# VectorE's program written in an order of its own, with statistics, normalization and rotation cut into single operations

## The chip, the cores and the metric

The kernel runs on the 8 cores of one Trainium2 chip. Each core has five engines that work side by side and meet only at semaphores: TensorE (PE in the profile; PEld is its weight load), VectorE (DVE), ScalarE (ACT), GpSimd (POOL) and SyncE (SP, which here only issues DMAs). Each engine executes its own list of instructions strictly in order. The metric is the device time of the slowest core in microseconds; the program is the same on all cores, and each core has its own tokens.

## The reference

One layer with attention and a feed-forward part side by side, in float32 on the host side:

```python
xn = layernorm(x)                                  # x: [2, 8192, 2048]
q, k = rope(xn @ Wq + bq, xn @ Wk + bk)            # 16 query heads, 4 key/value heads of 128
attn = softmax(causal(q @ k.T / sqrt(128))) @ v    # v = xn @ Wv + bv
x = x + (attn @ Wo + bo) + ffn(xn)                 # ffn: gate, up (5632 wide), silu, down; 8-bit weights
```

Cores 0 to 3 work on the first sequence, 4 to 7 on the second. Each core makes keys and values for all 8192 tokens of its sequence, but queries, attention and the feed-forward part only for its own 2048 tokens.

## The kernel before

The host-side function `schedule()` writes one list, `SEQ`, of everything that TensorE does up to the end of attention and the output projection. Its items are background jobs `("J", job, m0, m1)` (matmuls m0 to m1 of a job), score blocks `("S", i)` and value blocks `("AV", i)` of attention, two key tiles each, and one mark. Every engine's program is a loop over this same list: each does its share of an item when it comes to it, and waits on semaphores for the rest. After the list the feed-forward part follows in loops of its own, which the change leaves alone.

The jobs. x comes in 64 tiles of 128 tokens. `T j` transposes half a normalized tile (8 transposes; b is the half), `V`, `K`, `Q` are projections of 16 matmuls with 512 columns, over rounds of 512 tokens (16 rounds, a or r is the round) or, for Q, 4 blocks of own tokens with 16 heads each. `KN` and `QN` sum squares, `CK` and `CQ` spread a bound for the exponent's offset, `AT` transposes a finished head, `WO` is the output projection. Rounds 0 to 3 run alone, then `V` of round 4 alternates with the first `Q`, and from the seventh `Q` of block 0 on the jobs are cut into pieces between the blocks of attention. All jobs share two PSUM banks. A big job keeps one bank; the small jobs inside it and the next big job take the other. A job can start only when the job before it in its bank has been evicted.

VectorE's share, and the names that matter below:

- Evictions of `T` (L886), `V` (L911, from round 4 on), `AT` (L957), and the short reductions for `KN` (L917), `QN` (L929), `CQ` (L940). ScalarE evicts `K` and `Q` into `kb` (L1061), `V` of rounds 0 to 3, and the second half of `T` for tiles below 16. At the end of an attention unit (a head and a block of tokens) VectorE divides (L858, L862), and TensorE's first value block of the next unit waits for that.
- `ln_stats(j)`, four `bn_stats` and a `bn_aggr` (L770, L773), written right behind the eviction of `T j-2`, second half. `ln_norm(j)` (L781), behind the eviction of `T j-1`, first half.
- `rope_end()`, the rotation of a finished `K` or `Q`: two half-height products (L823, L825), a product (L827), a sum (L838) and a square for `KN`/`QN` (L848), in one run. A finished job is put on `rope_left`, and the rotation is written at the next of certain items: behind an eviction of `T`, `V` or `AT`, at the start of a `KN`, a `QN` or a unit, or at the end of the next `K` or `Q`.

So VectorE's order is fixed when the program is built, and in it each of these groups stands as one block. SyncE loads tile a+3 of x behind `ln_norm(a+1)`, and stores rotated keys behind the rotation, in the order of `SEQ` too.

Of the kernel before, what the change touches and what calls it, by code (L numbers as in the profile page):

```python
# [12 lines left out]
ALU = mybir.AluOpType  # L13
# [223 lines left out]

def ring_trigger():
# [10 lines left out]
RING_AT = ring_trigger()  # L249


def build_program():
# [129 lines left out]
    with contextlib.ExitStack() as stack:  # L382
# [108 lines left out]

        def on_scalar(job):

            return (job[0] == "V" and job[1] < 4) or (job[0] == "T" and job[1] < 16 and job[2] == 1)
# [251 lines left out]
        def vector_program(e):  # L746
            count = [0]

            def mark(ins):

                count[0] += 1
                ins.then_inc(s_seq, 1)

            def settle(e):
                e.wait_ge(s_seq, count[0])
# [10 lines left out]
            def ln_stats(j):  # L766
                i = j % 2
                x_loaded(e, j)
                for k in range(4):
                    st = e.bn_stats(out=stats[i][:, k, :], in_=xbuf[j][:, 512 * k:512 * (k + 1)])  # L770
                mark(st)
                settle(e)
                e.bn_aggr(out=mv[i][:], in_=stats[i].rearrange("p a c -> p (a c)")  # L773
                          ).then_inc(s_var, 1)
# [28 lines left out]
            ln_stats(0)  # L803
# [3 lines left out]
            rope_left = []  # L807

            def rope_end():

                if not rope_left:
                    return
                kind, a, b = job = rope_left.pop()
                src = kb[ROPE_NO[job] % 2]
                tab = ktab if kind == "K" else qtab
                if b == 0:
                    if kind == "K":
                        e.wait_ge(s_ktab, 16 * (a + 1))
                    else:
                        e.wait_ge(s_qtab, 16 * (a + 1))  # L820
                job_evicted(e, job)

                e.tensor_tensor(out=rb[0:64, :], in0=src[64:128, :], in1=tab[64:128, 512:1024],  # L823
                                op=ALU.mult)
                mark(e.tensor_tensor(out=rb[64:128, :], in0=src[0:64, :], in1=tab[0:64, 512:1024],  # L825
                                     op=ALU.mult))
                mark(e.tensor_tensor(out=t1[:], in0=src[:], in1=tab[:, 0:512], op=ALU.mult))  # L827
                if kind == "K":
                    n = 4 * a + b
                    if n >= 2:  # L830
                        e.wait_ge(s_kst[n % 2], 16 * (n // 2))
                    dest = ktst[n % 2][:]
                else:

                    job_done(e, job)
                    dest = qt[:, b * 512:(b + 1) * 512]
                settle(e)
                e.tensor_tensor(out=dest, in0=t1[:], in1=rb[:], op=ALU.add  # L838
                                ).then_inc(s_rope, 1)
                if kind == "K":  # L840
                    if a and b == 0:
                        job_done(e, ("QN", a // 4 - 1, 3) if a % 4 == 0 else ("KN", a - 1, 0))
                elif b == 0:
                    job_done(e, ("KN", 4 * a + 3, 0))
                elif b % 4 == 0:
                    job_done(e, ("QN", a, b // 4 - 1))
                roped(e, kind, a, b)
                e.tensor_tensor(out=sqb[b % 4][:], in0=dest, in1=dest, op=ALU.mult  # L848
                                ).then_inc(s_ksq if kind == "K" else s_qsq, 1)
            for x, it in enumerate(SEQ):  # L850
                if it[0] == "AV":
                    i = it[1]
                    u, p = PAIRS[i]
                    s, h = UNITS[u]
                    if p < 8 * (s + 1) - 1:
                        continue
# [12 lines left out]
                    continue  # L869
                if (it[0] == "S" and PAIRS[it[1]][1] == 0) or (  # L870
                        it[0] == "J" and it[2] == 0 and it[1][0] in ("KN", "QN")):
                    rope_end()
                if it[0] != "J" or it[3] != JOB_MM[it[1][0]]:
                    continue
# [4 lines left out]
                if kind == "T":  # L879
                    j, r = a, a // 4  # L880
                    if not on_scalar(job):
                        if r >= 2 and j % 4 == 0 and b == 0:
                            job_done(e, ("K", r - 2, 3))
                            e.wait_ge(s_own, r - 1)
                        job_done(e, job)
                        e.tensor_copy(out=xnT[r % 2][:, 8 * b:8 * b + 8,  # L886
                                                     (j % 4) * 128:(j % 4 + 1) * 128],
                                      in_=BKH[bank].rearrange("p (a c) -> p a c", a=8)
                                      ).then_inc(free, 1)
                    if b == 0 and 2 <= j + 1 < 64:  # L890
                        ln_norm(j + 1)
                    rope_end()
# [5 lines left out]
                elif kind in ("K", "Q"):  # L898
                    if kind == "K" and a == 0 and b == 0:
                        e.wait_ge(s_const, 16)  # L900

                        e.tensor_copy(out=maskb[:, :, :],
                                      in_=idm_f[:, 128:256].rearrange("p (t c) -> p t c", t=2)
                                      ).then_inc(s_prep, 1)
                    rope_end()
                    rope_left.append(job)
                elif kind == "V":
                    if not on_scalar(job):
                        job_done(e, job)
                        v_buffer_free(e, a, b)  # L910
                        e.tensor_copy(out=vst[b % 2][:, :, 0:128],  # L911
                                      in_=BK[bank].rearrange("p (g c) -> p g c", g=4)
                                      ).then_inc(free, 1)
                        rope_end()
# [28 lines left out]
                elif kind == "AT":  # L943
# [15 lines left out]
                    rope_end()  # L959
# [418 lines left out]
```

## Time and profile before

| | us |
|---|---|
| median of 3 runs (4099.95 to 4167.69) | 4105.04 |
| the profiled execution, its own time | 4100.12 |
| its span on the slowest core, core 2 | 4098.3 |
| spans of the 8 cores | 4074.1 to 4098.3 |
| mean granted TensorE clock of core 2 | 0.983 |

| engine | busy us | share of the span |
|---|---|---|
| PE | 3858.4 | 94% |
| ACT | 1486.5 | 36% |
| DVE | 1427.8 | 35% |
| POOL | 383.9 | 9% |

The busy time is an average over stages. A line of a timeline gives start, duration, engine, line of the kernel, operation, output and inputs, the number of merged instructions, and in brackets how long the engine had been idle before and what released it. A line of waits gives the waiting engine with tile and line, what released it, the total in microseconds, how often, and the longest. A line of stretches gives the stretch, its length, the busy time of the engines PE, PEld, DVE, ACT, POOL, the granted TensorE clock (1.00 is 2.4 GHz), the share of the DMA engines and GB/s.

### The profile page before, as it was taken

The page shows a single profiled execution, that of the slowest core. Times are in us where ns is not written, and L with a number is a line of the kernel's source. Part 1 is how long each engine was busy: PE and PEld are TensorE (multiplying, and loading weights), DVE is VectorE, ACT ScalarE, POOL GpSimd, SP SyncE. Part 2 cuts the span into 40 slices and gives each one's busy share as a digit, 9 for nine tenths or more (in the row PEclk, how much of TensorE's full clock was granted, in tenths as well). Part 3 has the DMA queues.
Part 4 walks back from the last instruction along what each step waited for, and adds up shares of the span by engine and source line. Part 5 has one row for each costly group of instructions (what it writes and reads, how often), then busy time and mean ns, then how long its engine had stood idle before and what let it go on. Part 6 is the DMA issues. An engine that isn't in the chain of part 4 may idle for free.

```text
span 4098.3 us, 67091 instructions; the slowest of 8 cores (4074.1 to 4098.3 us)
## 1 busy us (share of the span) xinstructions
PE 3858.4 (94%) x25236; PEld 2050.8 (50%) x25236; DVE 1427.8 (35%) x1999; ACT 1486.5 (36%) x1786; POOL 383.9 (9%) x906
## 2 busy tenths in 40 slices
PE   4867889999999999999999999999999999999998
PEld 2424445555566666666664444444444444444443
DVE  5855765665444333210111222222222222222221
ACT  3213335666777778888883001011000111100000
POOL 0002222222211111110111000000000000000000
PEclk9989999999999999999999999999999999999999
DMA  7564354334432144424425311111234111111222
GB/s 219 152 165 83 116 147 92 111 114 127 78 105 93 43 115 96 132 63 114 114 64 126 93 37 42 37 41 41 75 104 131 42 37 39 39 37 46 87 91 81
DMA packets 172586, 365.50 MB, mean 89 GB/s; under 512 B 45424, under 2 KB 74352, under 8 KB 163056
## 3 DMA queue, kind: packets, MB, share of 16 engines
q1 hardware_dynamic: 158256, 310.34, 25.4%
q0 software_dynamic: 14016, 50.87, 7.7%
q8 instruction: 210, 3.44, 0.4%
q14 instruction: 104, 0.85, 0.1%
HBM read 346.40 MB, written 65.08 MB: 100 GB/s over the span
## 4 chain that ended last, share of the span: by engine, by line
PE 82%; DVE 8%; DMA 5%; issue 3%; ACT 1%; POOL 0%; DVEq 0%; SPq 0%; ACTq 0%; POOLq 0%
PE P L1115 15%; PE P L1272 15%; PE P L1123 15%; PE P L1166 11%; PE P L1146 10%; PE P L1249 4%; PE P L1240 4%; PE P L1222 3%; PE P L1227 3%; DMA wqb<-wq_t 2%; DVE stats L770 1%; DMA xt<-x_ownT 1%; DVE rb L825 1%; DVE t L827 1%; PE P L1216 1%
## 5 line engine op out<-in xcount | busy, mean ns | idle before, releaser
L1047 ACT ACTIVATE ptb<-P,ccol 128x1024 bf16<-128x1024 f32 (+7 forms) x1280 | 1215.8, 963 | 547.1 <-PE P L1146 469.0
L1166 PE MATMUL P<-vring,ptb 128*128 128x129 bf16 x8704 | 712.6, 222 | 32.1 <-DVE attb L862 18.4
L1166 PEld LDWEIGHTS P<-vring,ptb 128*128 128x128 bf16 x8704 | 593.1, 98 | 274.1 <-issue 58.7
L1146 PE MATMUL P<-qt,kring 128*128 128x512 bf16 (+7 forms) x2560 | 672.1, 345 | 1.3 <-ACT ptb L1047 0.4
L1095 ACT ACTIVATE fgo<-P,cst_s 128x512 f32<-128x512 f32 x176 | 120.9, 687 | 1459.3 <-PE P L1115 1459.3
L1115 PE MATMUL P<-xnf,wgb 128*128 128x512 bf16 x2816 | 622.2, 379 | 1.1 <-DVE ost L966 1.0
L1123 PE MATMUL P<-xnf,wub 128*128 128x512 bf16 x2816 | 622.2, 379 | 0.0
L1272 PE MATMUL P<-gu,wdb 128*128 128x512 bf16 x2816 | 608.1, 379 | 0.0
L1115 PEld LDWEIGHTS P<-xnf,wgb 128*128 128x128 bf16 x2816 | 275.2, 98 | 333.7 <-issue 1.7
L1272 PEld LDWEIGHTS P<-gu,wdb 128*128 128x128 bf16 x2816 | 275.2, 98 | 332.6
L1123 PEld LDWEIGHTS P<-xnf,wub 128*128 128x128 bf16 x2816 | 275.1, 98 | 332.7
L987 DVE SCALAR_TENSOR_TENSOR gu<-P,cst_s,fgo 128x512 bf16<-128x512 f32 x176 | 132.1, 751 | 868.0 <-PE P L1123 868.0
L1146 PEld LDWEIGHTS P<-qt,kring 128*128 128x128 bf16 x2560 | 246.8, 98 | 251.6 <-issue 18.8
L691 POOL TENSOR_TENSOR ptb<-ptb,maskb 128x128 bf16<-128x128 bf16 x512 | 250.6, 490 | 1150.7 <-ACT ptb L1047 1058.8
L1240 PE MATMUL P<-xoT,wqb 128*128 128x512 bf16 x1024 | 292.2, 394 | 27.2 <-DMA wqb<-wq_t 21.4
L1222 PE MATMUL P<-xnT,wkb 128*128 128x512 bf16 x1024 | 291.0, 391 | 27.1 <-DVE xnT L886 14.2
L1227 PE MATMUL P<-wvb,xnT 128*128 128x512 bf16 x1024 | 281.4, 391 | 30.2 <-DVE vst L911 19.5
L1249 PE MATMUL P<-feat,wob 128*128 128x512 bf16 x1024 | 292.6, 382 | 11.9 <-DVE ost L966 10.3
L966 DVE SCALAR_TENSOR_TENSOR ost<-P,cst_s,xt 128x512 f32<-128x512 f32 x64 | 48.0, 751 | 424.6 <-PE P L1249 384.5
L800 DVE TENSOR_SCALAR wdb<-wd 128x5632 bf16<-128x5632 uint8 x32 | 99.0, 3093 | 224.6 <-DMA wd<-wd 224.6
L770 DVE BATCH_NORM_STATS2 stats<-xb 128x6 f32<-128x512 f32 x240 | 147.8, 679 | 15.9 <-DMA xb<-x_perm 15.9
L886 DVE COPY xnT<-P 128x1024 bf16<-128x1024 bf16 x112 | 76.6, 684 | 220.0 <-PE P L1216 217.8
(75 smaller groups left out, 1890.9 us busy)
## 6 DMA issues: line engine op xcount, KB each, us to landing
xb<-x_perm SPq DMA_DIRECT2D x60, 1024.0 KB, 6.5
wqb<-wq_t POOLq DMA_DIRECT2D x64, 512.0 KB, 5.9
wg<-wg SPq DMA_DIRECT2D x88, 256.0 KB, 2.6
wu<-wu SPq DMA_DIRECT2D x88, 256.0 KB, 3.0
wd<-wd SPq DMA_DIRECT2D x32, 704.0 KB, 6.3
vring<-v_scr SPq DMA_DIRECT2D x40, 516.0 KB, 7.2
kring<-kt_scr SPq DMA_DIRECT2D x40, 512.0 KB, 6.1
wob<-wo_t POOLq DMA_DIRECT2D x32, 512.0 KB, 8.0
```

The lines of the kernel that those rows point to most:

```text
L691: e.tensor_tensor(out=ptb[i % 4][:, :, 32 * em:32 * em + 64], in0=ptb[i % 4][:, :, 32 * em:32 * em + 64], in1=maskb[:, :, :], op=ALU.mult) ...
L770: st = e.bn_stats(out=stats[i][:, k, :], in_=xbuf[j][:, 512 * k:512 * (k + 1)])
L1047: e.activation(out=ptb[i % 4][:, :, c0:512], in_=SB[i % 2][:, :, c0:512], func=AF.Exp, scale=EXPS, bias=ccol[:, h:h + 1]).then_inc(s_p, 1)
L1115: gmm = e.matmul(out=BK[b0 + tc], lhsT=wgb[pp][:, dt * 128:(dt + 1) * 128], rhs=xnf[:, dt, tc * 512:(tc + 1) * 512], start=(dt == 0), stop ...
L1123: umm = e.matmul(out=BK[b0 + 2 + tc], lhsT=wub[pp][:, dt * 128:(dt + 1) * 128], rhs=xnf[:, dt, tc * 512:(tc + 1) * 512], start=(dt == 0), ...
L1146: mm = e.matmul(out=SB[i % 2][:, t, c0:512], lhsT=kring[n % NSLOT][:, kt * 128:(kt + 1) * 128], rhs=qt[:, h * 512 + c0:(h + 1) * 512], sta ...
L1166: mm = e.matmul(out=AVQ[:, qi, 0:129], lhsT=ptb[i % 4][:, t, qi * 128:(qi + 1) * 128], rhs=vring[n % NSLOT][:, kt, :], start=(p == 0 and t ...
L1222: mm = e.matmul(out=BK[bank], lhsT=wkb[:, 512 * m + b * 128:512 * m + (b + 1) * 128], rhs=xnT[a % 2][:, m, :], start=first, stop=last)
L1227: mm = e.matmul(out=BK[bank], lhsT=xnT[a % 2][:, m, b * 128:(b + 1) * 128], rhs=wvb[:, 512 * m:512 * (m + 1)], start=first, stop=last)
L1240: mm = e.matmul(out=BK[bank], lhsT=wqb[b % 2][:, m * 128:(m + 1) * 128], rhs=xoT[:, m, :], start=first, stop=last)
L1249: mm = e.matmul(out=BK[bank], lhsT=wob[wb][:, m * 128:(m + 1) * 128], rhs=feat[b][:, m, :], start=first, stop=last)
L1272: dmm = e.matmul(out=BK[2 * (o % 4) + tc], lhsT=wdb[m % 2][:, ht * 128:(ht + 1) * 128], rhs=gu[:, ht, tc * 512:(tc + 1) * 512], start=(ht ...
```

## The change

Only VectorE's program up to the end of `SEQ` is touched; TensorE, ScalarE, GpSimd and SyncE keep theirs, and VectorE executes the same operations on the same data. `ln_stats` is cut into four steps `("ST", j, k)` (the last with the aggregate), the rotation into five steps `("RO", job, k)`, and `("LN", j)` is `ln_norm`. A new host-side function `vector_order()` walks through `SEQ` with a clock: TensorE at 2300 columns per us, VectorE's operations at prices written in the code. Items that TensorE waits for (`urgent`: evictions, reductions, the division) are placed at the time at which the clock says that their matmuls end. The rest are chains with a deadline. Before an urgent item, steps are placed as long as one is `late` (a chain that must begin now to meet its deadline) or `fit` (a step that ends before the urgent item is ready), earliest deadline first; at its last allowed item a chain is written out.

```diff
+    took = {"T": 0.7, "V": 0.7, "KN": 1.0, "CK": 0.3, "QN": 0.8, "CQ": 0.3, "AT": 0.55, "WO": 0.8,
+            "K": 0.1}
+    begins = [c / 2300.0 for c in SEQ_COLS]
+    ends = begins[1:] + begins[-1:]
+    starts = {it[1]: x for x, it in enumerate(SEQ) if it[0] == "J" and it[2] == 0}
+    def urgent(it):
+        if it[0] == "AV":
+            u, p = PAIRS[it[1]]
+            return 1.3 if p == 8 * (UNITS[u][0] + 1) - 1 else 0.0
...
+        return took[it[1][0]]
+    def closes_rope(it):
+        if it[0] == "S":
+            return PAIRS[it[1]][1] == 0
+        return it[0] == "J" and (it[2] == 0 and it[1][0] in ("KN", "QN")
+                                 or it[3] == 16 and it[1][0] in ("K", "Q"))
...
+    def step(c):
+        nonlocal now
+        item, us, earliest = c[2].pop(0)
+        now = max(now, earliest) + us
+        order.append(item)
+        if not c[2]:
+            chains.remove(c)
+    for x, it in enumerate(SEQ):
+        for c in sorted(chains, key=lambda c: c[0]):
+            while c in chains and c[1] <= x:
+                step(c)
+        us = urgent(it)
+        if us:
+            while chains:
+                late = [c for c in chains if c[0] - sum(q[1] for q in c[2]) <= now]
+                fit = [c for c in chains if max(now, c[2][0][2]) + c[2][0][1] <= ends[x]]
+                if not late and not fit:
+                    break
+                step(min(late or fit, key=lambda c: c[0]))
+            now = max(now, ends[x]) + us
+            order.append(("U", x))
...
+        kind, a, b = it[1]
+        if kind == "T" and b == 0 and 2 <= a + 1 < 64:
+            x1 = starts[("T", a + 1, 0)]
+            chains.append([begins[x1] - 0.5, x1, [(("LN", a + 1), 1.4, ends[x])]])
+        elif kind == "T" and b == 1 and a + 2 < 64:
+            x1 = starts[("T", a + 1, 0)]
+            chains.append([begins[x1] - 0.5, x1, [(("ST", a + 2, k), 0.62 if k < 3 else 1.0, 0.0)
+                                                  for k in range(4)]])
+        elif kind in ("K", "Q"):
+            x1 = rope_until[x]
+            chains.append([begins[x1] - 0.3, x1, [(("RO", it[1], k), t, ends[x] + 1.2)
+                                                  for k, t in enumerate((0.7, 0.7, 0.7, 0.8, 0.5))]])
...
-            for x, it in enumerate(SEQ):
+            for item in VORDER:
+                if item[0] == "ST":
+                    ln_stats(item[1], item[2])
+                    continue
+                if item[0] == "LN":
+                    ln_norm(item[1])
+                    continue
+                if item[0] == "RO":
+                    rope(item[1], item[2])
+                    continue
+                it = SEQ[item[1]]
...
-                    if b == 0 and 2 <= j + 1 < 64:
-                        ln_norm(j + 1)
-                    rope_end()
-                    if b == 1 and j == 0:
-                        ln_stats(1)
-                        ln_norm(1)
-                    if b == 1 and j + 2 < 64:
-                        ln_stats(j + 2)
```

The five steps of `rope(job, k)` keep the waits of `rope_end()`: the table and ScalarE's eviction before step 0, the store of the buffer's last keys before step 3, the sums of squares that read the buffer before step 4.

## Rows read from the trace of the kernel before

**Rows 1.** Stretches of core 2: window, length, then busy time of each engine

```profile
60.00:230.00 170.00, 141.13 (x779) 66.05 (x778) 140.81 (x218) 47.46 (x81) 11.96 (x8) 0.93 0.53 146
230.00:380.00 150.00, 105.79 (x586) 50.73 (x584) 73.06 (x120) 35.39 (x57) 27.00 (x63) 0.85 0.62 133
380.00:640.00 260.00, 212.75 (x1547) 118.67 (x1546) 179.89 (x294) 87.71 (x146) 65.09 (x151) 0.95 0.44 120
640.00:1100.00 460.00, 433.13 (x3689) 265.91 (x3688) 252.87 (x414) 294.05 (x371) 104.29 (x242) 0.98 0.44 108
1100.00:1700.00 600.00, 574.46 (x5270) 368.20 (x5269) 218.29 (x362) 473.20 (x529) 104.13 (x248) 0.99 0.34 90
2210.00:4099.00 1889.00, 1864.63 (x8626) 842.81 (x8623) 485.38 (x462) 119.54 (x174) 7.38 (x12) 1.00 0.22 64
```

**Rows 2.** Waits of TensorE from 380 to 640 us

```profile
PE P L1230 <- DVE sqb L848: 7.9, 2, 4.5
PE P L1166 <- DVE attb L862: 4.4, 2, 3.0
PE P L1166 <- POOL ptb L691: 1.9, 1, 1.9
```

**Rows 3.** Waits of TensorE from 640 to 1100 us

```profile
PE P L1166 <- DVE attb L862: 7.1, 6, 3.4
PE P L1230 <- DVE sqb L848: 5.7, 2, 2.9
PE P L1240 <- DMA wqb<-wq_t: 4.8, 3, 2.0
PE P L1166 <- POOL ptb L691: 3.0, 7, 0.8
```

**Rows 4.** Waits of TensorE from 1100 to 1700 us

```profile
PE P L1166 <- POOL ptb L691: 6.8, 12, 1.4
PE P L1240 <- DMA wqb<-wq_t: 5.9, 2, 3.7
```

**Rows 5.** Waits of TensorE from 230 to 380 us

```profile
PE P L1227 <- DVE vst L911: 19.5, 1, 19.5
PE P L1240 <- DMA wqb<-wq_t: 10.7, 5, 3.4
```

**Rows 6.** Timeline around a late eviction of a `CQ`, 381 to 389 us

```profile
381.41 0.69 DVE L886 COPY xnT<-P 128x1024 bf16<-128x1024 bf16 x1 [3.28 <-PE P L1216]
383.16 0.17 PE L1237 MATMUL P<-dgq,ones 4*128 4x4 bf16 x1
385.88 2.46 DVE L770 BATCH_NORM_STATS2 stats<-xb 128x6 f32<-128x512 f32 x4
388.69 0.22 DVE L940 TENSOR_SCALAR csq<-P,mkb 128x4 f32<-128x4 f32 x1
389.06 1.44 PE L1222 MATMUL P<-xnT,wkb 128*128 128x512 bf16 x3 [4.97 <-DVE csq L940]
```

**Rows 7.** Timeline of one period of round 2, 122 to 131 us

```profile
122.42 0.63 DVE L886 COPY xnT<-P 128x1024 bf16<-128x1024 bf16 x1
124.74 0.69 DVE L823 TENSOR_TENSOR rb<-kb,ktab_s 64x512 f32<-64x512 f32 x1
127.75 0.43 DVE L848 TENSOR_TENSOR sqb<-ktst 128x512 bf16<-128x512 bf16 x1
127.97 0.69 ACT L1061 ACTIVATE kb<-P,cst_s 128x512 f32<-128x512 f32 x1 [0.92 <-PE P L1222]
130.84 0.63 DVE L886 COPY xnT<-P 128x1024 bf16<-128x1024 bf16 x1
```

**Rows 8.** Timeline at 135 us, GpSimd and VectorE

```profile
134.98 2.04 POOL L709 COPY xoT<-xnT 128x2048 bf16<-128x2048 bf16 x1 [37.41 <-ACT xnT L1069]
135.37 2.19 DVE L838 TENSOR_TENSOR ktst<-t,rb 128x512 bf16<-128x512 f32 x1
```

**Rows 9.** GpSimd's masking by its line: ns min/median/max

```profile
L691 POOL TENSOR_TENSOR ptb<-ptb,maskb x512: 415/426/1457, 294.6 to 2190.8; 128x128 bf16<-128x128 bf16 x171
```

More of the change, by code:

```diff
@@ L235, in ring_last_pair, with seq_columns @@
     return PAIR_NO[(16 * s + 4 * g + 3, 8 * j + 7)]
+def seq_columns():
+    total, at = 0, []
+    for it in SEQ:
+        at.append(total)
+        if it[0] == "S":
+            total += 1024
+        elif it[0] == "AV":
+            total += 1032
+        elif it[0] == "J":
+            total += (it[3] - it[2]) * (512 if JOB_MM[it[1][0]] == 16 else 128)
+    return at
+SEQ_COLS = seq_columns()
 def ring_trigger():
@@ L249, with on_scalar, vector_order @@
 RING_AT = ring_trigger()
+def on_scalar(job):
+    return (job[0] == "V" and job[1] < 4) or (job[0] == "T" and job[1] < 16 and job[2] == 1)
+def vector_order():
+    took = {"T": 0.7, "V": 0.7, "KN": 1.0, "CK": 0.3, "QN": 0.8, "CQ": 0.3, "AT": 0.55, "WO": 0.8,
[7 more added lines that the diff above has]
+            return 1.3 if p == 8 * (UNITS[u][0] + 1) - 1 else 0.0
+        if it[0] != "J" or it[3] != JOB_MM[it[1][0]] or it[1][0] == "Q" or on_scalar(it[1]):
+            return 0.0
+        if it[1][0] == "K" and it[1] != ("K", 0, 0):
+            return 0.0
+        return took[it[1][0]]
+    def closes_rope(it):
+        if it[0] == "S":
+            return PAIRS[it[1]][1] == 0
+        return it[0] == "J" and (it[2] == 0 and it[1][0] in ("KN", "QN")
+                                 or it[3] == 16 and it[1][0] in ("K", "Q"))
+    rope_until = {}
+    x1 = len(SEQ) - 1
+    for x in range(len(SEQ) - 1, -1, -1):
+        rope_until[x] = x1
+        if closes_rope(SEQ[x]):
+            x1 = x
+    order = []
+    now = 0.0
+    chains = []
+    def step(c):
[19 more added lines that the diff above has]
+            order.append(("U", x))
+        if it[0] == "J" and it[1] == ("T", 0, 1) and it[3] == 8:
+            order.extend([("ST", 1, k) for k in range(4)] + [("LN", 1)])
+        if it[0] != "J" or it[3] != JOB_MM[it[1][0]]:
+            continue
[11 more added lines that the diff above has]
+                                                  for k, t in enumerate((0.7, 0.7, 0.7, 0.8, 0.5))]])
+    for c in list(chains):
+        while c in chains:
+            step(c)
+    return order
@@ L252, in build_program @@
+VORDER = vector_order()
 def build_program():
@@ L490, in kv_stored @@
                     e.wait_ge(s_vst[i], 32 * r)
-        def on_scalar(job):
-            return (job[0] == "V" and job[1] < 4) or (job[0] == "T" and job[1] < 16 and job[2] == 1)
         LAST_JOBS = sorted(JOB_NO, key=JOB_NO.get)[-2:]
@@ L801, in cast_down @@
                                 scalar2=None, op0=ALU.add).then_inc(s_dc, 1)
-            ln_stats(0)
+            for k in range(4):
+                ln_stats(0, k)
             e.wait_ge(s_id, 16)
@@ L806, in vector_program, with rope @@
             ln_norm(0)
[L807 to L813, printed above, removed]
+            def rope(job, k):
+                kind, a, b = job
                 src = kb[ROPE_NO[job] % 2]
                 tab = ktab if kind == "K" else qtab
-                if b == 0:
-                    if kind == "K":
[L818 to L849, printed above, removed]
@@ L880, in vector_program @@
                     j, r = a, a // 4
[L881 to L889, printed above, removed]
@@ L890, in vector_program @@
-                    if b == 0 and 2 <= j + 1 < 64:
-                        ln_norm(j + 1)
-                    rope_end()
-                    if b == 1 and j == 0:
-                        ln_stats(1)
-                        ln_norm(1)
-                    if b == 1 and j + 2 < 64:
-                        ln_stats(j + 2)
[L898 to L906, printed above, removed]
-                elif kind == "V":
[L908 to L914, printed above, removed]
+                    if r >= 2 and j % 4 == 0 and b == 0:
+                        job_done(e, ("K", r - 2, 3))
+                        e.wait_ge(s_own, r - 1)
@@ new lines, in vector_program @@
+                    job_done(e, job)
+                    e.tensor_copy(out=xnT[r % 2][:, 8 * b:8 * b + 8,
+                                                 (j % 4) * 128:(j % 4 + 1) * 128],
+                                  in_=BKH[bank].rearrange("p (a c) -> p a c", a=8)
+                                  ).then_inc(free, 1)
+                elif kind == "K":
+                    e.wait_ge(s_const, 16)
+                    e.tensor_copy(out=maskb[:, :, :],
+                                  in_=idm_f[:, 128:256].rearrange("p (t c) -> p t c", t=2)
+                                  ).then_inc(s_prep, 1)
+                elif kind == "V":
+                    job_done(e, job)
+                    v_buffer_free(e, a, b)
+                    e.tensor_copy(out=vst[b % 2][:, :, 0:128],
+                                  in_=BK[bank].rearrange("p (g c) -> p g c", g=4)
+                                  ).then_inc(free, 1)
```

60 lines of the change are left out of this document (43 added, 17 removed).

## Prediction

> **What bounds the kernel now.** I read the stretches first. From 2210 us on TensorE is busy 1864.6 of 1889 us at full clock, and the change does not reach there: everything has to come from the first 2200 us. From 60 to 230 us TensorE and VectorE are both busy for about 141 of 170 us. From 380 to 640 us TensorE is busy for 212.8 of 260 us at a granted clock of 0.95, and VectorE for only 179.9; after that TensorE is nearly full, and VectorE ever emptier [rows 1]. TensorE is the bound, then, and the question is which of its waits VectorE's order makes.
>
> The waits answer that. From 380 to 640 us TensorE stands idle for 260 − 212.8 = 47.2 us, and GpSimd's masks have 1.9 of them; nearly all the rest, 45, names VectorE [rows 1, 2]. From 640 to 1100 us 26.9 us are idle; a load of `wqb` and the masks take 7.8, which leaves at most 19 for VectorE [rows 1, 3]. From 1100 to 1700 us 25.5 are idle and 12.7 are such foreign ones: at most 13 [rows 1, 4]. From 230 to 380 us 44.2 are idle, but 10.7 are `wqb` loads and 19.5 one eviction of `V`, which at that place waits for its staging buffer's store; some 14 remain [rows 1, 5]. From 60 to 230 us it is 29 [rows 1].
>
> The timeline shows what such a wait is. VectorE was idle for 3.28 us ahead of a `T` eviction at 381.41, then ran that, a whole rotation and the four statistics (from 385.88, 2.46 us), and only at 388.69 the 0.22 us of `csq`, whose matmul had ended at 383.33. TensorE lost 4.97 us, and its next three matmuls took 1.44 us, 0.48 each, where 512 columns take 0.21 at 2.4 GHz: they ran at the 1.2 GHz level [rows 6].
>
> **The change part by part.** No operation is added or removed, so the price is only in the order. I walked parts of the new planner, with its own prices and the columns of `SEQ`.
>
> *The good place.* At the `CQ` above the planner has the rotation of the last `K` as a chain from 1.2 us after that job. It puts two steps into the idle time ahead of the `T` eviction, three behind it, and the statistics, which would not fit and are not late, behind `csq`. From the durations in the trace `csq` then ends at about 381.4 + 0.7 + 2.0 + 0.2 = 384.3 instead of 388.9: 4.6 of the 4.97 us go, and some of the slow matmuls with them [rows 6].
>
> *What can't go.* `KN` and `QN` need the square at the end of the rotation of a job that ended just before; eviction 0.69 and rotation 124.74 to 128.18, that is 3.44, stand in a row whatever the order [rows 7]. I leave half of those waits: 4 of 7.9, 3 of 5.7 [rows 2, 3]. The first value block of a unit needs the division behind the last one of the unit before, 1.3 us by the planner's own price; I leave about half of that as well, 2.4 of 4.4 and 4 of 7.1 [rows 2, 3].
>
> *380 to 640 us.* 45 − 7.9 − 4.4 = 32.7 us are evictions behind a block of other work; between none and all of it goes, and as the one followed above goes nearly whole, but VectorE is 69% busy here and its steps can't all be moved, I take two thirds, 22. With the halves (4 + 2) it is 28. The clock costs up to 0.05 x 260 = 13; the share that goes with the waits, 0.6, gives 8. Together −36.
>
> *640 to 1100 us.* Of 19, 5.7 + 7.1 are the two kinds above, and 5.8 goes from them; I take 4 of the other 6. With 0.02 x 460 x 0.4 = 4 for the clock: −14, between 0 and −28.
>
> *1100 to 1700 us.* VectorE is 36% busy; 4.5 of 13, and 1 of the clock: −5.5.
>
> *60 to 380 us, the bad place.* The planner's clock falls behind in the first round. A `K` of round 0 has both halves of a tile inside it: 16 x 512 + 16 x 128 columns are 4.45 us for TensorE, but 0.7 + 1.4 + 2.86 + 3.4 = 8.36 for VectorE, 3.9 more. Rounds 1 to 3 have 8.01 against 8.36 in each of four periods and a `KN` on top, some 2 us per round. By the start of block 0's attention the clock of VectorE is about 20 us behind. There every chain is late, and a late chain goes ahead of the urgent item, whatever that costs TensorE. It recovers while only `Q` jobs run (59 us against 41 of work) and is even at about tile 22, near 370 us of the trace. So for rounds 1 to 3 the order becomes: eviction of `T`, normalization, statistics, rotation of the `K` that has just ended, next eviction of `T`. Before, that rotation was a period older. Now there is a loop: the eviction frees the bank for `K`; `K` and the half tile inside it, 9216 columns, take 3.84 us at 2.4 GHz; ScalarE evicts in 0.69; rotation 3.44; eviction 0.63. That is 8.6 with no gap, and about 9.1 with a tenth for each hand-over, against 130.84 − 122.42 = 8.42 now [rows 7]. Twelve periods at 0.2 to 0.7 are 2 to 8 us; I take 6. The same order puts rotations ahead of divisions and `AT` evictions up to 370 us: 3 more. No gain is booked here; if VectorE's 29 and 14 us of waits fell by a third the sum would be 14 better. Together +9, between −14 and +20.
>
> *What is late next.* A TensorE that runs ahead meets the next limits: loads of `wqb`, 4.8 to 10.7 us in a stretch and issued only when a `Q` has ended; ScalarE, 473 of 600 us busy from 1100 on; masks [rows 1, 3, 4, 5]. I give back a sixth of the 55.5 us gained: +9. SyncE waits for `ln_norm` before it loads the tile after next, with the stores of keys and values queued behind; a normalization now comes at most a rotation later, 3.4 us. Between 0 and 5, I take 2: the whole next period covers most of it.
>
> *The port.* At 135.37 the sum of a rotation took 2.19 us, and it ended 0.54 us after GpSimd's copy of 2.04 us, where the first product of a rotation takes 0.69 and all five operations together 3.44 [rows 7]: VectorE stood still for about 1.5 us until the copy had ended [rows 8]. GpSimd's masks take 426 ns in the median, and up to 1457 [rows 9]. The Trainium skill, page "SBUF — State Buffer", section "Who interferes with whom", says that a VectorE instruction with two SBUF inputs and a GpSimd one that reads SBUF exclude each other for the whole instruction, and all five operations of the rotation but none of the evictions are of that kind. The trace agrees (2.19 us). By that rule a rotation spread over gaps meets more masks, not fewer, and it is the third rival below.
>
> Sum: −36 − 14 − 5.5 + 9 + 9 + 2 = −35.5, taken against the profiled execution's own 4100.1: 4065. The median of the runs shown is 4105.0, 5 us higher.
>
> **The rivals.** *Full gain.* All waits on VectorE that an order can remove go, in the first 380 us too: 33 + 6 of the second stretch with its whole clock share 13, 10 + 6, 6.5, and 14 of the early 43, nothing given back: −88, 4012. For it: VectorE has room everywhere beyond 380 us. Against it: the late chains up to 370 us.
>
> *Given back.* The gain is met by VectorE's own load: from 380 to 640 us its operations are 180 us, and if TensorE ran without waits, in about 215, that is 84%, where a queue forms under any order; and by `wqb`. Then half of 36 and of 14 remains, −28 with 1100 to 1700, against +9 + 9: 4090.
>
> *The port.* Masks meet rotation steps more often. If a third of the 512 masks last 0.45 us longer and half of that reaches TensorE, it is 512 / 3 x 0.45 / 2 = 38 us, which takes the gain: 4103. Against it: in all masks cost TensorE at most 1.9 + 3.0 + 6.8 us now [rows 2, 3, 4].
>
> *Slower.* The backlog does not end at tile 22: rounds 4 to 7 have some 45 us of VectorE's work each in 50 of the planner's, so it shrinks slowly once there. Then every eviction from 380 to 640 us stands behind a rotation. There are about 32 of `T`, 16 of `V` and 13 of `AT`; with the 1.9 us that nine more matmuls of the open job cover, a rotation of 3.4 costs 1.5 each, 61 x 1.5 = 92 us, and what was to be gained is not: 4100 + 92 + 9 = 4200; with half of them 4155. It decides if the backlog is above some 3 us when the attention's `K` jobs begin.
>
> **How the numbers follow.** Partial gain, 4040 to 4090: 0.55. Full gain, 4000 to 4040: 0.14. Given back, 4085 to 4105: 0.15. Port, about 4103: 0.06. Slower, 4110 to 4200: 0.10. Two per cent is about what a measurement of this kernel can tell from no change; that is below 4023 and above 4187. Most of the full gain's lower half falls below, 0.10; the worst of the last case above, 0.04; within, 0.86. The range 4015 to 4112 leaves out about 0.07 below and 0.10 above.
>
> **What would show it.** Right: from 380 to 640 us TensorE's waits on VectorE fall from 45 to about 17 and the clock rises above 0.97; statistics stand in several pieces between evictions; rounds 1 to 3 have the rotation directly behind its eviction and take as long or longer. Wrong: waits on `xnT` or `vst` behind a rotation beyond 400 us (backlog), masks above 0.5 us in the median (port), waits on `wqb` doubled (given back), or rounds 1 to 3 shorter by over 2 us each, which would say that the loop is not there.

## The result, and the profile after

| | before | after |
|---|---|---|
| the profiled execution, its own time, us | 4100.12 | 4065.48 |
| slowest core and its span, us | core 2, 4098.3 | core 5, 4063.8 |
| span of core 2, us, and its granted clock | 4098.3, 0.983 | 4060.1, 0.986 |
| median of 5 runs each, us | 4105.04 | 4537.81 |
| ratio to the kernel before, 95% interval | | 0.992, 0.989 to 0.995 |

The median of after is no measure of the change: in three of its five runs the cores of at least one die ran at a lower granted clock (0.83 to 0.87), and these and the two longest runs of before are left out of the ratio. The ratio says 0.8% faster; between the two profiled executions it is 35 us. The interval leaves out "no change", though the gain is below the 2% that the prediction took for the least that can be told. The prediction said 4065.

The total is as predicted, but its parts are not. The stretches of core 2, to be held against [rows 1], with the same columns:

```profile
60.00:230.00 170.00, 137.29 (x776) 65.30 (x790) 137.34 (x218) 46.51 (x82) 11.67 (x9) 0.96 0.53 150
230.00:380.00 150.00, 100.19 (x585) 50.48 (x594) 73.67 (x124) 35.60 (x57) 28.72 (x64) 0.86 0.56 119
380.00:640.00 260.00, 213.72 (x1565) 122.05 (x1594) 185.81 (x305) 94.27 (x155) 69.15 (x160) 0.95 0.48 129
640.00:1100.00 460.00, 441.48 (x3800) 276.77 (x3872) 256.54 (x420) 311.07 (x386) 105.81 (x247) 0.99 0.43 108
1100.00:1700.00 600.00, 575.09 (x5285) 375.56 (x5383) 210.82 (x348) 482.68 (x536) 100.61 (x246) 1.00 0.37 100
```

From 380 to 640 us, where 36 us were to come from, TensorE is busy for 213.7 us against 212.8 and the clock is 0.95 as before. (The trace of after lacks some matmuls of core 2: 1565 stand beside 1594 weight loads. On cores 1, 3, 5 and 7, complete in both traces, TensorE is busy for 217.7 us in the mean against 215.5, which says the same.) A stretch by the clock holds other work once a kernel runs ahead, so I also set the same operation of both traces side by side: VectorE's reductions for certain `KN` and `QN`, on core 2. Each figure is how many us a kernel is ahead of the one before at that point.

| point (its time before, us) | after | e1 | e2b | e3 | e4 | e5 |
|---|---|---|---|---|---|---|
| `KN` of round 0 (111.2) | 2.1 | 1.8 | 1.0 | 7.2 | 7.1 | 1.3 |
| `KN` of round 3 (226.1) | 3.4 | 3.1 | 2.3 | 16.9 | 10.0 | 1.1 |
| `QN` of block 0, fourth (377.1) | 3.6 | 14.0 | 16.7 | 27.9 | 25.4 | 2.7 |
| `KN` of round 7 (585.5) | 18.1 | 38.2 | 32.4 | 48.8 | 46.1 | 3.3 |
| `QN` of block 1, first (639.0) | 14.1 | 38.9 | 42.3 | 46.4 | 54.0 | −12.9 |
| `QN` of block 2, third (1125.2) | 28.8 | 51.6 | 48.0 | 58.0 | 69.9 | −18.1 |
| `QN` of block 3, last (1684.0) | 37.1 | 60.1 | 57.6 | 68.4 | 80.4 | −15.3 |
| mean of 8 cores, `KN` of round 3 | 2.7 | 2.0 | 2.3 | 15.7 | 7.4 | −0.3 |
| mean of 8 cores, `QN` of block 0, fourth | 3.4 | 7.5 | 10.2 | 15.7 | 14.0 | −2.8 |
| mean of 8 cores, `QN` of block 1, first | 15.4 | 31.9 | 33.8 | 34.4 | 38.4 | −13.1 |
| mean of 8 cores, `QN` of block 3, last | 31.2 | 49.8 | 46.3 | 49.6 | 56.3 | −11.3 |

(e1 to e5 are the experiments below. The last four rows set each core against the same core of before. Core 2 is before's slowest core but not that of the others, so its gain is above the mean; single cores differ widely, at the last point from 36.9 to 80.4 in e4, so a few us on core 2 alone say little.) In the column of after the gain stands still twice: from 9.0 at 342 us to 3.6 at 377, and from 18.1 to 14.1 at the end of the second stretch. TensorE's waits from 230 to 380 us, and then from 380 to 640 us, name the reason; each line gives the total, how often, and the longest:

```profile
PE P L1316 <- DVE vst L1002: 20.0, 1, 20.0
PE P L1319 <- DVE fstg L1047: 10.1, 1, 10.1
PE P L1329 <- DMA wqb<-wq_t: 6.8, 5, 2.5
...
PE P L1333 <- DVE vst L1002: 12.3, 2, 12.0
PE P L1311 <- DVE xnT L989: 7.9, 4, 2.5
PE P L1305 <- DVE fstg L1047: 4.5, 6, 2.5
PE P L1329 <- DMA wqb<-wq_t: 3.6, 3, 1.8
PE P L1333 <- DVE xnT L989: 3.3, 3, 1.2
PE P L1311 <- DVE csq L1030: 3.2, 1, 3.2
```

The 20.0 was there before (19.5, [rows 5]); it stays in every run. The single waits of 10.1 and 12.0 us are new. `fstg` and `vst` are staging buffers that VectorE fills when it evicts an `AT` or a `V`, and SyncE stores from there. The timeline around the first:

```profile
352.44 1.33 DVE L883 TENSOR_SCALAR xnb<-xb,mv,rstd 128x2048 bf16<-128x2048 f32 x1
353.84 0.34 SPq L645 DMA_DIRECT2D xb<-x_perm  x1
354.28 0.94 SPq L572 DMA_DIRECT2D v_scr<-vst  x2
355.31 4.56 SPq L696 DMA_DIRECT2D ft_scr<-fstg  x2
...
370.78 0.48 DVE L1047 TENSOR_SCALAR fstg<-P,cst_s 128x512 bf16<-128x512 bf16 x1 [10.93 <-DMA ft_scr<-fstg]
371.52 1.86 PE L1319 MATMUL P<-sqb,onehot 128*4 128x512 bf16 x4 [10.14 <-DVE fstg L1047]
```

Read from below: TensorE waited 10.14 us for an eviction into `fstg`; VectorE had stood for 10.93 us because the buffer's last store had not landed; SyncE issued that store only at 355.31, behind a load of x at 353.84, and this load came right after a normalization (L883) that ended at 353.77. SyncE's own waits from 230 to 640 us show how long it had stood in front of that load:

```profile
SPq L644 <- DVE xnb L883: 206.0, 16, 95.6
```

The longest wait for a normalization is 95.6 us; in the whole of the kernel before it is 12.6. The normalization of tile 22 (`LN 22`) came some 95 us after SyncE had asked for it, and the stores of `AT` and `V` that stand behind the load in SyncE's list came as late. The second stall, at 604.59 on VectorE, begins the same way, with `LN 37` at 582.66; behind it, moreover, SyncE's issue of the store of `V` took 9.08 us, from 585.03.

### The profile page after: what moved, and what is told of

The parts are those of the page before. It is cut to its first block, busy times and chain, and to the rows that moved or that the text cites. A ratio compares the mean times of both kernels' runs of the same rounds, so it can differ in the third digit from the quotient of the medians.

```text
span 4063.8 us, 67091 instructions; the slowest of 8 cores (4044.7 to 4063.8 us)
## 1 busy us (share of the span) xinstructions
PE 3838.3 (94%) x25236; PEld 2047.4 (50%) x25236; DVE 1423.0 (35%) x1999; ACT 1486.5 (37%) x1786; POOL 383.0 (9%) x906
## 3 DMA queue, kind: packets, MB, share of 16 engines
q1 hardware_dynamic: 158256, 310.34, 25.4%
## 4 chain that ended last, share of the span: by engine, by line
PE 84%; DMA 6%; DVE 5%; issue 2%; ACT 1%; POOL 1%; SPq 0%; DVEq 0%; ACTq 0%; POOLq 0%
PE P L1204 15%; PE P L1361 15%; PE P L1212 15%; PE P L1255 11%; PE P L1235 10%; PE P L1338 4%; PE P L1311 4%; PE P L1329 4%; PE P L1316 3%; DMA wqb<-wq_t 2%; DMA xt<-x_ownT 2%; DVE stats L871 1%; DMA v_scr<-vst 1%; PE P L1305 1%; DMA xe<-x_perm 1%
## 5 line engine op out<-in xcount | busy, mean ns | idle before, releaser
L1316 PE MATMUL P<-wvb,xnT 128*128 128x512 bf16 x1024 | 278.9, 387 | 21.9 <-DVE vst L1002 15.3
L1311 PEld LDWEIGHTS P<-xnT,wkb 128*128 128x128 bf16 x1024 | 90.5, 99 | 101.3 <-issue 51.8
```

Source lines behind the costliest of these rows:

```text
L1311: mm = e.matmul(out=BK[bank], lhsT=wkb[:, 512 * m + b * 128:512 * m + (b + 1) * 128], rhs=xnT[a % 2][:, m, :], start=first, stop=last)
L1316: mm = e.matmul(out=BK[bank], lhsT=xnT[a % 2][:, m, b * 128:(b + 1) * 128], rhs=wvb[:, 512 * m:512 * (m + 1)], start=first, stop=last)
```

## The experiments

My theory after this: the late `LN`, through SyncE's queue, costs the two stalls, and the order of eviction and rotation in rounds 1 to 3 costs a longer period. The rivals: the stalls are only where waits that VectorE's load makes anyway show up (then the time would be lost elsewhere); and the gain comes from putting urgent items at their due time, not from the cut into single operations.

The experiments ran on three chips. The kernel before took 4093.0 us at its lowest on the chip of e1 to e4, 4097.6 on that of e2b and e5 to e7, and 4096.8 on that of e8 and e9 (4095.3 in the runs of the result). Each ratio is to the kernel before on the same chip.

**e1, `LN` directly behind its eviction.**

```diff
-            x1 = starts[("T", a + 1, 0)]
-            chains.append([begins[x1] - 0.5, x1, [(("LN", a + 1), 1.4, ends[x])]])
+            order.append(("LN", a + 1))
+            now = max(now, ends[x]) + 1.4
```

> The changed kernel with one edit: each normalization is placed directly behind the first T eviction that precedes it, as in the kernel before; statistics and rotation stay with the planner. Theory (SyncE's queue): two normalizations, of tiles 22 and 38, stand late in the new order, SyncE waits for them in front of a load of x, and the stores of AT and V behind it come late; TensorE loses 10.1 us at a QN near 370 us and 12.0 us at an AT near 605 us by that. So both waits fall below 5 us and 2 us, and the kernel takes 15 to 30 us less than the changed one: 4035 to 4050. Rival (transfers): the stores are late because the ring loads fill the DMA engines, as the 19.5 us on V before and 20.0 us after show; then both waits stay at about 10 us and the time stays near 4065. Rival (VectorE's load): the waits come from a backlog of VectorE; then they move to other evictions and the time stays within 8 us of 4065.

Measured: 4048.9 us (4093.0 before, same chip); this rests on one run, so there is no interval. On core 2 the wait of 10.1 is gone, that of 12.0 is 6.0, and the longest wait for a normalization is back at 2.2 us. SyncE's wait from 230 to 640 us:

```profile
SPq L644 <- DVE xnb L883: 9.8, 5, 2.2
```

Its stretches from 230 to 640 us show TensorE busy for 18 us more in the second one than after, and the clock higher in both (0.90 and 0.97):

```profile
230.00:380.00 150.00, 106.79 (x641) 52.68 (x638) 84.99 (x141) 39.80 (x66) 29.61 (x70) 0.90 0.59 130
380.00:640.00 260.00, 231.47 (x1749) 132.26 (x1750) 186.49 (x308) 105.60 (x168) 73.61 (x169) 0.97 0.54 134
```

By the table core 2 is 10.4 us further ahead than after at 377 us and 24.8 at 639, the mean of the eight cores 4.1 and 16.5. So the time of the stalls did not return elsewhere. But the second stall is not gone on all cores: it is below 5 us on four of them, 5.6 and 6.0 on two, and 10.0 and 10.5 on cores 1 and 7, and core 1 is the slowest of e1. No `LN` is late there (the longest wait for one is 2.0 us), but SyncE's issue of a store of `V`, behind ring loads (the keys and values that attention reads), took 13.86 us. For this stall the rival on transfers is right in part.

**e2 and e2b, the loads moved instead.** VectorE's order is left as in the changed kernel; SyncE issues two loads of x later in its list, so that nothing stands behind them. The first attempt moved tiles 24 and 40, the second 24 and 39:

```diff
+                    if kind == "T" and b == 0 and a in (22, 37):
+                        e.wait_ge(s_xn, a + 1)
+                        e.dma_start(out=xb[a % 2][:], ...)
-                    if m1 == JOB_MM["T"] and kind == "T" and b == 0 and 8 <= a + 3 < 64:
+                    if m1 == JOB_MM["T"] and kind == "T" and b == 0 and 8 <= a + 3 < 64 \
+                            and a not in (21, 36):
```

> The changed kernel, VectorE's order untouched; only SyncE's loads of tiles 24 and 40 are issued one tile later in its list, at the start of T 22 and T 38, so that it does not stand waiting for the late normalizations in front of the stores. Theory (SyncE's queue): the late normalizations themselves are harmless; the waits of 10.1 and 12.0 us fall as in e1_ln_first and the time to 4035 to 4055, less what the later loads cost (statistics of tiles 24 and 40 may wait 1 to 5 us). Rival (transfers): the waits stay, time near 4065. Rival (VectorE's load): same, near 4065.

> As e2_load_later, with the second moved load at tile 39 (behind the late normalization of tile 37), which is the one that SyncE stood at near 580 us; in e2_load_later it was tile 40, and there the wait of 10.1 us at the AT stayed. Theory (SyncE's queue): both waits fall, below 3 and 7 us, with VectorE's order as in the changed kernel; 4035 to 4052. Rival (transfers): the wait at the AT stays at about 10 us as in e2_load_later, 4050 to 4060.

Measured: e2 took 4054.6 and 4055.8. Its first stall went, its second stayed, 10.1 us, because I had moved the wrong load: the one that blocks waits for `LN 37` and loads tile 39. e2b took 4050.4 to 4053.5, ratio 0.983 (0.978 to 0.987), with both stalls gone: on none of the eight cores does TensorE wait for 5 us or more at either place. VectorE's order is that of the changed kernel; only SyncE's list differs. So it is SyncE's queue that carries the loss, not VectorE's lateness itself.

**e5, the late `LN` alone, in the kernel before.** `LN 22` and `LN 37` are written at about the late places of the changed kernel; nothing else is altered.

```diff
+                    if i == 23:
+                        ln_norm(22)
-                    if b == 0 and 2 <= j + 1 < 64:
+                    if b == 0 and 2 <= j + 1 < 64 and j not in (21, 36):
+                        if (a, b) == (8, 1):
+                            ln_norm(37)
```

> The kernel before, with two single operations moved and nothing else: the normalizations of tiles 22 and 37 stand where the changed kernel has them, ahead of the division of the third attention unit and behind the eviction of V 1 of round 8. Theory (SyncE's queue): SyncE then waits for them in front of a load of x, the stores behind it come late, and TensorE gets waits of 5 to 12 us on AT and V evictions near 380 us and 620 us; the kernel takes 10 to 25 us more than before. Rival (transfers or VectorE's load): two operations of 1.34 us moved into idle time of VectorE change nothing; within 4 us of before.

Measured: 4115.7 and 4122.6, against 4097.6 at the lowest for the kernel before on the same chip. Other runs of that kernel reach into this range, so the totals alone don't show the loss; the traces do. On core 2 the same chain appears, with a TensorE wait of 14.18 us (another of 16.1 stands at the second place):

```profile
350.76 1.34 DVE L781 TENSOR_SCALAR xnb<-xb,mv,rstd 128x2048 bf16<-128x2048 f32 x1
354.79 1.18 SPq L595 DMA_DIRECT2D ft_scr<-fstg  x2
371.70 0.48 DVE L961 TENSOR_SCALAR fstg<-P,cst_s 128x512 bf16<-128x512 bf16 x1 [10.03 <-DMA ft_scr<-fstg]
372.44 1.86 PE L1234 MATMUL P<-sqb,onehot 128*4 128x512 bf16 x4 [14.18 <-DVE fstg L961]
```

Over the eight cores the first wait is 5.2 us or more on seven, and the second 9.7 to 16.1 us on all; the kernel before has neither. So two operations of 1.34 us in late places cost a kernel that is otherwise the old one 15 us on core 2 and 11 in the mean of the cores (from 26 lost to 10 won).

**e3, an urgent item is not overtaken.** A chain counts as late only if it must begin before the urgent item is due, whatever the planner's clock says by then:

```diff
-                late = [c for c in chains if c[0] - sum(q[1] for q in c[2]) <= now]
+                late = [c for c in chains if c[0] - sum(q[1] for q in c[2]) <= ends[x]]
```

> The changed kernel with one edit in the planner: whether a chain is late is judged at the time at which the urgent item's matmuls end, not at VectorE's own clock, which stands up to 25 us behind by its end of round 3. So urgent items go first again where the planner has a backlog. Theory (loop): in rounds 1 to 3 the rotation of the K that has just ended stands ahead of the next T eviction and makes a period of 9.13 us out of 8.4; without it the period falls to 8.3 to 8.6, rounds 1 to 3 take 4 to 9 us less, and as normalizations still come late, the waits of 10 and 12 us stay: 4055 to 4062. Rival: rounds 1 to 3 are bound by VectorE's 8.2 us of work per period and a round boundary that gives back what a period gains; they take the same 113.5 us between the first and the fourth KN, and the time is near 4065.

Measured: 4048.3 to 4055.2, ratio 0.984 (0.977 to 0.990). The `LN` is as late as after (SyncE waits 90.1 us) and the stalls stay, 8.8 and 11.0 us. In the mean of the eight cores e3 is ahead of the changed kernel by 4.4 us at the `KN` of round 0, 13.0 at that of round 3, and 18.3 at 1684 us, so nearly half of the gain is in rounds 1 to 3. Rows of the changed kernel's timeline at 123 to 133 us, `T` evictions (L989) and the first and last operation of a rotation (L925, L950):

```profile
123.26 0.68 DVE L989 COPY xnT<-P 128x1024 bf16<-128x1024 bf16 x1
129.04 0.69 DVE L925 TENSOR_TENSOR rb<-kb,ktab_s 64x512 f32<-64x512 f32 x1 [1.09 <-ACT kb L1150]
132.05 0.42 DVE L950 TENSOR_TENSOR sqb<-ktst 128x512 bf16<-128x512 bf16 x1
132.40 0.68 DVE L989 COPY xnT<-P 128x1024 bf16<-128x1024 bf16 x1
```

The same in e3:

```profile
116.43 0.63 DVE L989 COPY xnT<-P 128x1024 bf16<-128x1024 bf16 x1
124.45 0.63 DVE L989 COPY xnT<-P 128x1024 bf16<-128x1024 bf16 x1
125.11 0.69 DVE L925 TENSOR_TENSOR rb<-kb,ktab_s 64x512 f32<-64x512 f32 x1
128.12 0.42 DVE L950 TENSOR_TENSOR sqb<-ktst 128x512 bf16<-128x512 bf16 x1
132.52 0.69 DVE L989 COPY xnT<-P 128x1024 bf16<-128x1024 bf16 x1
```

After, the eviction waits for the whole rotation of the `K` that has just ended, and that waited 1.09 us for ScalarE: 132.40 − 123.26 = 9.14 a period. In e3 the eviction goes first: 8.02 and 8.07, against 8.42 before [rows 7]. The normalization has moved as well: it stands right behind the eviction after, and behind the rotation in e3. From `KN` of round 0 to that of round 3 it is 105.2 us in e3 (103.8 to 107.8 on the eight cores) and 113.5 after.

**e4, both edits, e1 and e3.**

> The changed kernel with both edits, of e1_ln_first and of e3_urgent_first. If the queue and the loop are separate causes their gains add: 4025 to 4045. If the loop is not there, as e1_ln_first. If neither, near 4065.

Measured: 4039.2 to 4042.6, ratio 0.981 (0.972 to 0.990), the lowest of all (e7 below comes within 4 us of it). From 380 to 640 us no TensorE wait on core 2 is above 3.7 us and the clock is 0.99:

```profile
380.00:640.00 260.00, 237.91 (x1840) 136.54 (x1839) 192.94 (x317) 114.99 (x177) 74.30 (x173) 0.99 0.55 135
```

The gains don't add in full. In the mean of the eight cores e1 and e3 are 18.5 and 18.3 us ahead of the changed kernel at 1684 us, and e4 is 25.1. One reason shows in rounds 1 to 3, which take 112.0 us in e4 (110.8 to 113.2 on the eight cores), where e1 takes 113.5 and e3 105.2. In e4 too the eviction goes ahead of the rotation, but by the edit of e1 the normalization stands right behind the eviction, where VectorE waits 0.31 us for ScalarE:

```profile
115.35 0.63 DVE L989 COPY xnT<-P 128x1024 bf16<-128x1024 bf16 x1
116.30 1.34 DVE L883 TENSOR_SCALAR xnb<-xb,mv,rstd 128x2048 bf16<-128x2048 f32 x1 [0.31 <-ACT rstd L1102]
123.77 0.63 DVE L989 COPY xnT<-P 128x1024 bf16<-128x1024 bf16 x1
```

The period is 123.77 − 115.35 = 8.42 us again, as before. So the order of eviction and rotation alone is worth 1.5 us in these rounds; the rest of e3's 8.3 comes only together with the later normalization. No run moves that alone.

**e6 and e7, is it the cut that brings the gain?** e6 is e1 with chains that can't be divided: a rotation or the statistics is placed as one block. e7 is e1 with the four statistics in one run behind their eviction, and only the rotation cut.

```diff
-        item, us, earliest = c[2].pop(0)
-        now = max(now, earliest) + us
-        order.append(item)
+        while c[2]:
+            item, us, earliest = c[2].pop(0)
+            now = max(now, earliest) + us
+            order.append(item)
...
```

(e6; its `fit` asks for room for the whole chain, so it also changes which runs are placed where.) For e7:

```diff
-            chains.append([begins[x1] - 0.5, x1, [(("ST", a + 2, k), 0.62 if k < 3 else 1.0, 0.0)
-                                                  for k in range(4)]])
+            order.extend([("ST", a + 2, k) for k in range(4)])
+            now = max(now, ends[x]) + 2.86
```

> e1_ln_first with chains that can't be cut: the planner places four statistics, or the five steps of a rotation, in one run, and a run fits only if all of it does. Theory (the cut): urgent items get in between the steps, and that is what takes TensorE's waits away from 380 to 640 us; without it most of the gain there goes back, 15 to 35 us more than e1_ln_first: 4065 to 4085. Rival (the order): the gain comes from starting whole blocks in VectorE's idle time, by deadline, and not from cutting them; within 8 us of e1_ln_first, near 4049.

> e1_ln_first with the statistics in one run directly behind their T eviction, as before; only the rotations are chains of the planner. Theory: urgent items that come within 2.8 us behind a second half of T wait again (V, AT, CQ); 8 to 20 us more than e1_ln_first: 4057 to 4069. Rival (rotations are all that matters, they are 3.4 us long and come for 128 jobs, the statistics for 64 tiles): within 5 us of e1_ln_first.

Measured: e6 4086.3 at its lowest, ratio 0.996 (0.991 to 1.000): 37 us behind e1 and 43 behind e7, which ran on the same chip, so without the cut little is left (11 us, lowest against lowest). On core 5 (granted clock 0.985), from 380 to 640 us, TensorE waits in e6 for evictions behind blocks:

```profile
PE P L1320 <- DVE xnT L990: 8.4, 2, 6.3
PE P L1256 <- DVE attb L973: 5.5, 4, 2.3
PE P L1306 <- DVE fstg L1048: 5.4, 6, 3.0
```

and TensorE is busy for 220.4 us there against 232.2 in e1. e7 took 4043.2 to 4048.4, ratio 0.982 (0.977 to 0.986): as fast as e1. I had expected a loss from it and was wrong. It is enough to cut the rotation; cutting the statistics as well is worth nothing in this order. No run cuts the statistics alone.

**e8 and e9, a planner that knows that TensorE waits.** In e8, e1 with an offset: where VectorE's clock puts an urgent item more than 1.5 us late, all later times of TensorE move by that. e9 is e8 with the statistics in one run as in e7.

```diff
-            now = max(now, ends[x]) + us
+            now = max(now, ends[x] + off) + us
+            off = max(off, now - us - ends[x] - 1.5)
...
```

> e1_ln_first with a planner whose TensorE stands still with VectorE: where an urgent item is placed more than 1.5 us late, everything that follows is moved by the excess, so no backlog of 25 us builds up on paper. Theory (loop, from the 14 us that e3_urgent_first won in rounds 1 to 3): the rotation goes behind the T eviction in rounds 1 to 3, as in e4_ln_and_urgent, and attention up to 370 us has its urgent items first too; 4025 to 4042, at or below e4_ln_and_urgent. Rival (the backlog on paper is a true one): nothing is won beyond e1_ln_first, 4045 to 4052.

> e8_honest_clock with the statistics in one run behind their T eviction, as in e7_rotation_only: the planner has the rotations alone. If cutting the statistics is worth nothing, within 8 us of e8_honest_clock; if it is worth something once the backlog is gone, 10 us or more above it.

Measured: e8 4044.6 to 4050.5, ratio 0.986 (0.983 to 0.989), nothing beyond e1, as the rival had it; in rounds 1 to 3 core 2 is 2.0 us behind the kernel before at `KN` 3. e9 4059.1 to 4064.8, ratio 0.989 (0.984 to 0.994), 14 us worse than e8 and 19.3 us behind at `KN` 3. So what cutting the statistics is worth depends on the planner (nothing in e1, 14 us in e8). Why the offset makes rounds 1 to 3 worse stays open.

## Why the prediction was right in sum, point by point

**SyncE's term, +2: wrong, about 22.** The step that failed is "a normalization now comes at most a rotation later, 3.4 us". I had bounded the delay by what stands in front of an operation when its turn comes, and not asked when its turn comes. `LN` has a deadline far off, the start of the next `T`, and at tile 22 that lies behind a long stretch of `Q` jobs. It needs 1.4 us in one piece. With a clock that is behind, no such piece fits, and as its deadline is far it isn't late either. By the planner's own list it stood 81 items, 13 of them urgent, behind the eviction that it needs. (`LN 37` stood 11 items, six of them urgent, behind its own, with the clock within 2 us: a far deadline and short gaps were enough.) The planner saw its deadline as that of TensorE's next read; that SyncE waits for it before it goes on with its list was not in its plan. The stalls are 10.1 and 12.0 us on core 2; taking them away gave 15 to 19 us (e1 16.5 and e2b 15.1 in time, their lowest runs against the 4065.5 of after; 18.5 and 15.1 at 1684 us in the mean of the cores), and adding the cause to the kernel before cost 11 in that mean in e5.

**60 to 380 us, +9: wrong, −3.6, and −14 without the stall on core 2 (−7.5 in the mean of the cores).** The loop that I predicted is there, with 9.14 us a period against my 8.6 to 9.1. But rounds 1 to 3 take 113.5 us against 114.8 before, not 6 more. TensorE's waits from 60 to 230 us, first before, then after, tell why:

```profile
PE P L1222 <- DVE xnT L886: 7.9, 4, 2.9
PE P L1230 <- DVE sqb L848: 4.8, 1, 4.8
PE P L1227 <- DVE mk L917: 4.5, 3, 1.6
...
PE P L1311 <- DVE xnT L989: 14.5, 12, 1.9
PE P L1316 <- DVE mk L1007: 2.1, 3, 1.4
```

The longer periods stand in the waits for `T` evictions, 27.0 us in all against 16.1. What the `KN` at the end of a round costs, the waits for the rotation's square and for the reduction, fell from 9.3 to 2.1. The granted clock is 0.96 against 0.93. I had written that no gain is booked here, and that was the step that failed. Nor is the loop only the order of eviction and rotation: as e4 shows, that alone is 1.5 us. From 230 us on, where I had 3 us of loss, the changed kernel was 5.6 us further ahead by 342 us, before the stall ate it. e1 has 10.9 by 377 us (5.5 in the mean), with the clock at 0.90 against 0.85.

**380 to 640 us, −36: wrong as it stands, −10.5; without the stalls −25.** After, 14.1 − 3.6 = 10.5. Waits on VectorE other than the stall are some 29 us, where I had 45 fall to 17, and the clock did not rise to the 0.97 that was to show it. e1 gains 38.9 − 14.0 = 24.9 and e4 54.0 − 25.4 = 28.6, about 24.4 each in the mean of the cores, so the mechanism, evictions no longer behind a block, holds at about two thirds of its size, and e6 shows that it needs the cut.

**640 to 1100, −14, and 1100 to 1700, −5.5: right.** 28.8 − 14.1 = 14.7 and 37.1 − 28.8 = 8.3 on core 2, 10.6 and 5.3 in the mean. The waits for the rotation's square, 5.7 in [rows 3], are 0.4; those for the division, 7.1, are 4.8:

```profile
PE P L1255 <- DVE attb L972: 4.8, 3, 2.7
...
PE P L1329 <- DMA wqb<-wq_t: 1.6, 2, 0.9
```

**Given back, +9: smaller.** `wqb` loads cost 6.8 + 3.6 + 1.6 = 12.0 us up to 1100 us against 10.7 + 4.8 = 15.5 before, so they did not take the place of the waits after the change. They are the longest waits of e2b from 380 to 640 us (9.9, longest 6.7), a kernel that runs further ahead.

**The rivals.** *Port:* the masks' median is 426 ns before [rows 9] and after, and TensorE's waits on them over the whole run fall from 12.4 to 10.4 us:

```profile
L792 POOL TENSOR_TENSOR ptb<-ptb,maskb x512: 415/426/1420, 289.9 to 2150.7; 128x128 bf16<-128x128 bf16 x171
```

*Slower:* the planner's own clock is 16 to 25 us late in rounds 1 to 3 and up to tile 21. At tile 22, where I had walked it to even and the attention's `K` jobs begin, it is still 5.3 us late, and up to 6.3 at tile 24. So the rival's condition, more than 3 us, held. What failed is its claim that the backlog then shrinks slowly: from tile 25 on, to the end of this stretch, the clock is at most 3.3 us late. *Full gain:* e4 comes nearest, 61 us of the 88.

In sum, on core 2, SyncE's queue took 20 us more than predicted, the first 380 us gave 23 more than predicted (some 15 and 17 in the mean of the cores), and the second stretch fell short by about what I had put down as given back. The number was right by errors that cancel; the shares of the gain were not.

## What to carry over

When an operation is moved on one engine, list the queues that wait for it, DMA queues first, and what is queued behind the waiting entry there: its deadline is the earliest need of all of these, not only that of the engine that reads its result. A planner that fills gaps starves a long step with a far deadline, above all when its clock runs behind, and lets late steps overtake urgent ones; two edits of a line or two each against that gave another 25 us or so beside the change's 35. Two edits' gains need not add: where one operation stands decides what moving another is worth. Cut what is longest between two urgent items (here the rotation), and measure each cut by itself. Read more than one core: single cores here differ by more than most of the effects.

## What the runs showed of the hardware

The issue of a DMA on SyncE took 0.3 to 0.5 us in most rows (0.34 at 353.84), but several us when many transfers had just been issued: in e1 the store of one `V` block behind ring loads, a tile of x and the store of `xoT` took 13.53 us, in which SyncE issued nothing else:

```profile
548.08 0.68 SPq L645 DMA_DIRECT2D xb<-x_perm  x1
548.91 0.79 SPq L675 DMA_DIRECT2D xo_scr<-xoT  x1
549.79 13.53 SPq L572 DMA_DIRECT2D v_scr<-vst  x1
563.42 2.98 SPq L696 DMA_DIRECT2D ft_scr<-fstg  x1
```

So a staging buffer's store can be late though nothing that it waits for is: e1 keeps a stall of 6.0 us on core 2, and of 10.5 on core 7, without any late `LN`. The wait of 20.0 us (19.5 before, [rows 5]) fits this too: in the changed kernel the issue of a store of `V` at 230.91 us, behind ten ring loads, took 24.70 us. And a store issued by 360 us landed only at 370.7 in the changed kernel. The Trainium skill, page "DMA: Bandwidth & Descriptors", section "Issuing engines are not separate DMA queues", says that DMAs started by different engines share the same 16 DMA engines, and that the time a sequencer takes to start one is "usually small relative to the DMA itself". For most issues here the rows agree (0.34 us for the load at 353.84, and 5.9 us in the median until such a load has landed); for those behind a burst they don't (13.53 us). That the transfers ahead are what held the issue is argued from the order of the rows; no run shows it.
